# Cross-attention and quantized feed-forward on eight cores: where the second bias is added, what turns the last weight block, and the order of every engine's list

## The chip, the cores and the metric

One Trainium2 chip, eight cores, each with half a batch (1,024 rows of 512). The metric is the device time of the slowest core in microseconds, from its first to its last instruction with what lies around it.

## The reference, cut to what matters

```python
x = x + xattn(layernorm(x), ctx_1024, mask, Wq, bq, Wk, bk, Wv, bv, Wo, bo)    # x 4x2048x512, ctx 4x77x512
x = x + ffn(layernorm(x), w_fc, b_fc, w_proj, b_proj)

def ffn(x, w_fc, b_fc, w_proj, b_proj):            # w_fc 2048x512, w_proj 512x2048
    h = gelu(block_quant(x) @ block_quant(w_fc).T + b_fc)
    return block_quant(h) @ block_quant(w_proj).T + b_proj
# block_quant: each 32 neighbours share the exponent of their largest; mantissas are rounded to 3 bits
```

## The kernel before

Each core has eight tiles of 128 rows, in two groups of four. Every engine's work is a list written out by hand at the end of its block; an engine works its list strictly in order, and semaphores tie the lists together. SyncE's queue (SP) issues all loads, transposing transfers and stores, in its own order.

Weights. The two weight matrices come as four blocks each, `("wfc", 0)` to `("wfc", 3)` and `("wp", 0)` to `("wp", 3)`, 1 MB each, into a ring of three buffers. VectorE takes the maxima of the 32-blocks (`quant_max`, L1067), GpSimd makes a scale of them (`w_scale`, L349 and L351), VectorE adds and subtracts it (`quant_out`, L1092 and L1105). TensorE turns the bf16 values (`turn`, L741), two halves of a block, and ScalarE takes them out of PSUM (`turn_away`, L509). The last block, `("wp", 3)`, is turned by a transposing transfer instead (`wflip`, L262); `wp_turned` and `wp_rows` on TensorE know of it.

Attention. `job` on TensorE (L774 to L790) makes the keys of the context (`k`), their product with Wq (`keys`), the mean of the keys (`key_mean`), the values (`v`) and the turned rows (`xT0`, `xT1`); ScalarE takes them out. `centre_keys` on VectorE adds the mean. `scores`, the softmax (`scores_out`, `scores_max`, `exps`, `probs_divided`), `probs_turned`, `attend` and `attn_out` give x1, the attention's result with the residual. `warm` issues products whose results nobody reads.

Feed-forward. Layer norm's statistics (`ln2`), `normalize` on ScalarE, quantization of two tiles at once (`("x", 0)` to `("x", 3)`), then for each tile T two halves `fc(T, u)` of 8 products into PSUM that ScalarE has seeded with the first bias (`seed`, L581), `gelu` (L593), VectorE's maximum (`hid_max`, L1112), GpSimd's scale (`h_scales`, L362 and L364), VectorE's output (`hid_out`, L1121), the transposing transfer (`flip`, L257; tile 7 is turned by TensorE) and `proj(T, ...)`: 17 products (L931) in five quarters, 4, 4, 4, 4 and 1. `h_scales(n)` waits until `flip(n - 2)` has landed, since it writes into the same buffer. The 17th product takes the block sums (`block_sums`, L903) that undo the shift of the quantized values.

The second bias. ScalarE seeds the bank of `proj` with x1 (`proj_seed`, L554) and takes the result out (`projected`, L599), scaled by UNSCALE. The bias is added by one product ahead of the first quarter (L918): `bproj_part` holds it as three bf16 parts in rows 0, 64 and 96, made by `cut_bias` on ScalarE (L519) and `rest_of_bias` on GpSimd (L409) from three loads of one row.

## Time and profile before

| | us |
|---|---|
| median of 3 runs | 145.25 (144.54 to 145.68) |
| the profiled execution | 145.19 |
| its span, slowest core | 143.5 (cores 142.5 to 143.5) |
| busy, share of the span: TensorE | 128.9 (90%) |
| VectorE | 113.8 (79%) |
| ScalarE | 89.8 (63%) |
| GpSimd | 53.7 (37%) |
| HBM read | 16.37 MB |

The span runs from the core's first to its last instruction; all rows below are from one execution on the slowest core. Products are pipelined and the end of each is modelled, so two neighbouring rows of TensorE overlap. A row of idle time names what ended it. A share of the whole span averages over stages with different limits, which is why the rows further down go by stretches.

### The profile page before, as it was taken

What the parts mean: (1) busy time and instruction counts of PE and PEld (TensorE: products, weight loads), DVE (VectorE), ACT (ScalarE), POOL (GpSimd) and SP (SyncE); (2) the same over time, 40 slices, a digit from 0 to 9 for tenths busy, and PEclk for the clock granted to TensorE, in tenths of its full rate; (3) what the DMA queues carried; (4) which work ended last, traced back from release to release, by engine and by line L of the source; (5) the groups of instructions that cost most, each with busy time, mean ns of one, the idle gap of its engine ahead of it and who ended that gap; (6) DMA issues with size and microseconds to landing.
All of it is one profiled execution on the core that took longest, in us unless ns stands there. A gap on an engine that the chain in (4) does not pass through costs nothing.

```text
span 143.5 us, 2055 instructions; the slowest of 8 cores (142.5 to 143.5 us)
## 1 busy us (share of the span) xinstructions
PE 128.9 (90%) x758; PEld 73.7 (51%) x758; DVE 113.8 (79%) x127; ACT 89.8 (63%) x137; POOL 53.7 (37%) x61
## 2 busy tenths in 40 slices
PE   1995699999998999997789899999999999998990
PEld 0343535999997474584434254454444444444540
DVE  4549699897969988899998899999899699765000
ACT  3000401506834799999999999998997475635041
POOL 7030303998230498500749359005700326230000
PEclk9999559999999999999999999999999999999999
DMA  4999999999998995000000044726081666789003
GB/s 114 210 300 328 308 317 336 293 354 338 321 325 219 276 314 210 20 2 0 0 0 0 0 83 77 146 42 115 5 155 39 116 117 185 150 177 248 32 0 146
DMA packets 24935, 23.02 MB, mean 160 GB/s; under 512 B 18446, under 2 KB 18830, under 8 KB 24030
## 3 DMA queue, kind: packets, MB, share of 16 engines
q1 hardware_dynamic: 24926, 22.90, 58.2%
q8 instruction: 6, 0.10, 0.3%
q14 instruction: 3, 0.02, 0.1%
HBM read 16.37 MB, written 2.10 MB: 129 GB/s over the span
## 4 chain that ended last, share of the span: by engine, by line
PE 44%; ACT 22%; DMA 16%; DVE 8%; issue 3%; POOL 3%; SPq 2%; ACTq 0%; POOLq 0%
DMA hid<-in_WkT 8%; DMA hqT<-h_val 8%; PE fc_ps L878 7%; PE fc_ps L790 7%; PE attn_ps L829 6%; PE proj_ps L931 5%; DVE h_val L1121 5%; PE turn_ps L741 4%; ACT fc_ps L581 4%; PE attn_ps L810 3%; ACT hid L593 3%; ACT wpT L509 3%; PE attn_ps L931 3%; PE proj_ps L798 3%; PE fc_ps L778 2%
## 5 line engine op out<-in xcount | busy, mean ns | idle before, releaser
L878 PE MATMUL fc_ps<-wfcT,xqT 128*128 128x512 bf16 x128 | 29.7, 379 | 1.6 <-ACT fc_ps L581 1.4
L362 POOL TENSOR_SCALAR h_pow<-h_top 128x64 f32<-128x64 int16 x8 | 11.0, 1375 | 30.2 <-DVE h_top L1112 28.8
L1092 DVE SCALAR_TENSOR_TENSOR q_raw<-w_in,q_mid 128x2048 bf16<-128x2048 f32 x8 | 18.3, 2288 | 4.8 <-POOL q_mid L351 4.8
L1121 DVE SCALAR_TENSOR_TENSOR h_val<-hid,h_val 128x2048 bf16<-128x2048 f32 (+1 forms) x9 | 18.4, 2049 | 3.8 <-POOL h_val L364 3.8
L829 PE MATMUL attn_ps<-identb 128*128 128x512 bf16 x58 | 18.3, 474 | 3.0 <-DVE identb L1201 3.0
L878 PEld LDWEIGHTS fc_ps<-wfcT,xqT 128*128 128x128 bf16 x128 | 12.0, 98 | 17.4 <-issue 3.9
L593 ACT ACTIVATE hid<-fc_ps 128x1024 f32<-128x1024 f32 x16 | 16.3, 1020 | 6.9 <-PE fc_ps L878 6.8
L1112 DVE TENSOR_REDUCE h_top<-hid 128x64 f32<-128x2048 f32 x8 | 18.1, 2278 | 0.0
L581 ACT ACTIVATE fc_ps<-bfc 128x1024 f32<-128x1024 f32 x16 | 16.3, 1025 | 0.5 <-PE fc_ps L829 0.2
L931 PE MATMUL proj_ps<-wpT,hqT 128*128 128x512 bf16 x68 | 16.0, 379 | 0.6 <-DMA hqT<-h_val 0.6
L509 ACT ACTIVATE wfcT<-turn_ps 128x1024 bf16<-128x1024 bf16 x8 | 8.0, 1024 | 13.5 <-PE turn_ps L741 13.4
L931 PE MATMUL attn_ps<-wpT,hqT 128*128 128x512 bf16 x68 | 15.9, 379 | 0.0
L1067 DVE TENSOR_REDUCE q_top<-w_in 128x64 f32<-128x2048 f32 x7 | 15.8, 2277 | 0.0
L1105 DVE TENSOR_TENSOR q_val<-q_raw,q_mid 128x2048 bf16<-128x2048 bf16 (+1 forms) x12 | 13.5, 1127 | 0.4
L349 POOL TENSOR_SCALAR q_pow<-q_top 128x64 f32<-128x64 int16 x8 | 5.5, 689 | 20.5 <-DVE q_top L1067 15.5
L741 PE MATMUL turn_ps<-identb,q_val 128*128 128x128 bf16 x144 | 10.7, 219 | 2.6 <-DVE q_val L1105 2.0
L829 PEld LDWEIGHTS attn_ps<-identb 128*128 128x128 bf16 x58 | 6.8, 120 | 12.1 <-issue 6.1
L741 PEld LDWEIGHTS turn_ps<-identb,q_val 128*128 128x128 bf16 x144 | 9.2, 99 | 5.1 <-DVE q_val L1105 2.7
L931 PEld LDWEIGHTS proj_ps<-wpT,hqT 128*128 128x128 bf16 x68 | 6.6, 98 | 8.6 <-DMA hqT<-h_val 1.0
L931 PEld LDWEIGHTS attn_ps<-wpT,hqT 128*128 128x128 bf16 x68 | 6.6, 98 | 7.8 <-DMA hqT<-h_val 0.3
L810 PEld LDWEIGHTS attn_ps<-keysT,hid 128*128 128x128 f32 x64 | 7.7, 192 | 1.4 <-ACT x L543 1.1
L810 PE MATMUL attn_ps<-keysT,hid 128*128 128x77 f32 x64 | 7.9, 275 | 0.3 <-ACT x L543 0.3
(100 smaller groups left out, 197.4 us busy)
## 6 DMA issues: line engine op xcount, KB each, us to landing
w_in<-in_w_proj SPq DMA_DIRECT2D x4, 1024.0 KB, 15.3
w_in<-in_w_fc SPq DMA_DIRECT2D x3, 1024.0 KB, 10.3
xin<-in_x SPq DMA_DIRECT2D x2, 1024.0 KB, 16.6
out<-x SPq DMA_DIRECT2D x8, 256.0 KB, 3.2
w_in<-in_w_fc SPq DMA_DIRECT2D x4, 256.0 KB, 3.5
hid<-in_WkT SPq DMA_DIRECT2D x1, 1024.0 KB, 12.1
x<-in_WqN SPq DMA_DIRECT2D x1, 1024.0 KB, 10.8
x<-in_WvT SPq DMA_DIRECT2D x1, 1024.0 KB, 16.7
```

The lines of the kernel that those rows point to most:

```text
L581: nc.scalar.activation(fc_ps[u][:, :], bfc[:, u * HALF:(u + 1) * HALF], ACT.Copy, scale=1.0 / UNSCALE)\
L593: nc.scalar.activation(hid[T % HID_RING][:, u * HALF:(u + 1) * HALF], fc_ps[u][:, :], ACT.Gelu, scale=UNSCALE).then_inc(staged[u], 1)
L741: mm = nc.tensor.transpose(turn_ps[k % 2][:, j * P:(j + 1) * P], src[:, col:col + P], identb[:, :])
L810: mm = nc.tensor.matmul(attn_ps[:, t * S2:(t + 1) * S2], xT[g][:, t, c, :], keysT[:, c, :], start=(c == 0), stop=(c == KC - 1))
L829: return nc.tensor.matmul(bank[:, :], identb[:, :], identb[:, :].rearrange("p (o n) -> p o n", o=1).broadcast_to([P, E // P, P]), start=Tr ...
L878: mm = nc.tensor.matmul(fc_ps[u][:, j * E:(j + 1) * E], xqT[:, T, c, :], wfcT[:, c, cols], start=False, stop=(c == KC - 1), skip_group_che ...
L931: mm = nc.tensor.matmul(bank[:, :], hqT[:, T % HQT_RING, c, :], wpT[:, HC, :] if c == HC else wp_rows(c), start=False, stop=(c == HC), ski ...
L1067: nc.vector.tensor_reduce(q_top[:, slot, :], w_in[:, w % W_RING, :].rearrange("p (b j) -> p b j", j=BLK), AX.X, ALU.max, apply_absolute_va ...
L1092: nc.vector.scalar_tensor_tensor(out=q_raw[:, 0:blocks * BLK].rearrange("p (b j) -> p b j", j=BLK), in0=src, scalar=SHRINK, in1=mid[:, :, ...
L1105: nc.vector.tensor_tensor(q_val[:, slot, 0:blocks * BLK].rearrange(shape, j=BLK // 2, w=2), q_raw[:, 0:blocks * BLK].rearrange(shape, j=BL ...
L1112: nc.vector.tensor_reduce(h_top[:, n % 2, :], hid[n % HID_RING].rearrange("p (b j) -> p b j", j=BLK), AX.X, ALU.max, apply_absolute_value= ...
L1121: nc.vector.scalar_tensor_tensor(out=h_val[:, n % H_RING, b.start * BLK:b.stop * BLK].rearrange("p (b j) -> p b j", j=BLK), in0=hid[n % HI ...
```

## The change

1. `projected` moves from ScalarE to VectorE: one instruction takes the bank of `proj`, multiplies by UNSCALE and adds the bias, which one load spreads over all 128 rows (`bproj_rep`). The bias product on TensorE, `cut_bias`, `rest_of_bias`, three memsets and three one-row loads go.
2. The block `("wp", 3)` is turned by TensorE and taken out by ScalarE like the others; `wflip` goes.
3. The lists of all engines and of the loads have a new order. The rows of group 0 are loaded ahead of Wk, the context ahead of all; the turned rows of group 0 come ahead of the keys.

The diff, cut to its core (of ScalarE's list the part from the turns of the last block on):

```diff
 JOBS = [
-    ("k", 0), ("k", 1), ("k", 2), ("k", 3), ("key_bias", 0), ("keys", 0), ("xT0", 0), ("xT0", 1),
-    ("key_mean", 0), ("xT0", 2), ("xT0", 3), ("v", 0), ("v", 1), ("v", 2), ("v", 3), ("xT1", 0), ("xT1", 1),
-    ("xT1", 2), ("xT1", 3),
+    ("xT0", 0), ("xT0", 1), ("k", 0), ("k", 1), ("k", 2), ("k", 3), ("xT0", 2), ("xT0", 3), ("key_bias", 0),
+    ("keys", 0), ("key_mean", 0), ("v", 0), ("v", 1), ("v", 2), ("v", 3), ("xT1", 0), ("xT1", 1), ("xT1", 2),
+    ("xT1", 3),
 ]
...
-        bproj_rest = sb("bproj_rest", [P, E], F32)
-        bproj_part = sb("bproj_part", [P, E], BF16)
-        unscale_rows = sb("unscale_rows", [P, P], BF16)
+        bproj_rep = sb("bproj_rep", [P, E], F32)
...
-            def wflip(n):
-                i = PLACE["wp", n]
-                sp.wait_ge(q_done, i + 1)
-                sp.dma_start_transpose(wpT[:, n * KC:(n + 1) * KC, :].rearrange("p c (r f) -> p (c r) f", f=P),
-                                       q_val[:, i % Q_RING, :]).then_inc(w_flipped[n], 16)
 
...
-                    sp.wait_ge(rest_zeroed, 1)
-                    for r in PART_ROWS:
-                        sp.dma_start(bproj_rest[r:r + 1, :], b_proj.rearrange("(a n) -> a n", a=1)).then_inc(rest_in, 16)
+                    sp.dma_start(bproj_rep[:, :], b_proj.rearrange("(a n) -> a n", a=1).broadcast_to([P, E]))\
+                        .then_inc(proj_bias_in, 16)
...
+            load("ctx")
             load_part(0)
             load_part(1)
             load_part(2)
             load_part(3)
             load_weights(1)
-            load("ctx")
+            load_rows(0)
             load("wk")
-            load("bias")
             load_weights(2)
-            load_weights(3)
             load("columns")
             load("wq")
-            load_rows(0)
+            load_weights(3)
+            load("wv")
             load_weights(4)
-            load("wv")
             load("wo")
+            load("bo")
+            load_rows(1)
             load_weights(5)
-            load_rows(1)
-            load("bo")
             load("bfc")
             load_weights(6)
             load_weights(7)
             flip(0)
-            wflip(3)
+            load("bias")
             flip(1)
             flip(2)
+            store(0)
+            store(1)
             flip(3)
             flip(4)
-            store(0)
-            store(1)
             flip(5)
...
-            def rest_of_bias(n):
-
-                if n == 0:
-                    pool.wait_ge(rest_zeroed, 3)
-                pool.wait_ge(part_cut, n + 1)
-                need(pool, rest_less, n)
-                nc.gpsimd.tensor_tensor(bproj_rest[:, :], bproj_rest[:, :], bproj_part[:, :], ALU.subtract)\
-                    .then_inc(rest_less, 1)
-
...
-            def cut_bias(n):
-
-                if n == 0:
-                    act.wait_ge(rest_in, len(PART_ROWS) * 16)
-                    act.wait_ge(rest_zeroed, 3)
-                else:
-                    act.wait_ge(rest_less, n)
-                r = slice(PART_ROWS[n], P)
-                nc.scalar.activation(bproj_part[r, :], bproj_rest[r, :], ACT.Copy).then_inc(part_cut, 1)
-
...
-            def projected(T):
-                g, t = tile_of(T)
-                act.wait_ge(proj_done, T + 1)
-                nc.scalar.activation(x1[g][:, t, :], proj_banks[T % 2][:, :], ACT.Copy, scale=UNSCALE).then_inc(proj_out, 1)
...
             turn_away("wp", 2, 1)
+            normalize(2)
+            seed(3, 1)
+            turn_away("wp", 3, 0)
+            turn_away("wp", 3, 1)
             gelu(3, 0)
             seed(4, 0)
-            gelu(3, 1)
-            turn_away("x", 2, 0)
-            seed(4, 1)
             sums_away()
             proj_seed(1)
+            normalize(3)
+            turn_away("x", 2, 0)
+            gelu(3, 1)
+            seed(4, 1)
             gelu(4, 0)
...
-            normalize(3)
+            turn_away("x", 3, 0)
+            proj_seed(2)
             gelu(5, 0)
-            projected(0)
             seed(6, 0)
-            projected(1)
-            proj_seed(2)
-            proj_seed(3)
             gelu(5, 1)
-            turn_away("x", 3, 0)
             seed(6, 1)
-            gelu(6, 1)
             gelu(6, 0)
             seed(7, 0)
+            gelu(6, 1)
             seed(7, 1)
+            proj_seed(3)
             gelu(7, 1)
-            projected(2)
+            gelu(7, 0)
             proj_seed(4)
-            gelu(7, 0)
-            projected(3)
             proj_seed(5)
-            projected(4)
             proj_seed(6)
-            projected(5)
             proj_seed(7)
             turn_away("hid", 7, 0)
             turn_away("hid", 7, 1)
+            set_table(ACT.Gelu)
             turn_away("hid", 7, 2)
-            projected(6)
-            projected(7)
-            set_table(ACT.Gelu)
...
-                        if T == 0:
-                            pe.wait_ge(part_cut, len(PART_ROWS))
-                            pe.wait_ge(rest_zeroed, 3)
-                        nc.tensor.matmul(bank[:, :], unscale_rows[:, :], bproj_part[:, :], start=False, stop=False,
-                                         skip_group_check=True)
...
             warm(2)
             warm(2)
             warm(24)
-            turn("wfc", 0, 0)
-            turn("wfc", 0, 1)
-            job("k", 0)
             warm(7)
             warm(7)
+            turn("wfc", 0, 0)
+            job("xT0", 0)
+            job("xT0", 1)
+            turn("wfc", 0, 1)
             warm(6)
-            turn("wfc", 1, 0)
+            job("k", 0)
             warm(2)
             job("k", 1)
             job("k", 2)
             job("k", 3)
-            turn("wfc", 1, 1)
+            turn("wfc", 1, 0)
             warm(2)
             warm(2)
+            turn("wfc", 1, 1)
+            job("xT0", 2)
+            job("xT0", 3)
             job("key_bias", 0)
             job("keys", 0)
-            job("xT0", 0)
-            job("xT0", 1)
+            turn("wfc", 2, 0)
             job("key_mean", 0)
-            turn("wfc", 2, 0)
-            job("xT0", 2)
-            job("xT0", 3)
+            turn("wfc", 2, 1)
             warm(2)
-            scores(0, 0, 1)
-            turn("wfc", 2, 1)
-            turn("wfc", 3, 0)
-            scores(0, 2)
-            turn("wfc", 3, 1)
+            scores(0, 0)
             job("v", 0)
+            scores(0, 1, 2, 3)
             job("v", 1)
-            scores(0, 3)
             job("v", 2)
             job("v", 3)
+            ready_bank(0, 0)
             values()
+            job("xT1", 0)
             turn("wp", 0, 0)
-            ready_bank(0, 0)
-            job("xT1", 0)
             job("xT1", 1)
             job("xT1", 2)
+            turn("wfc", 3, 0)
             probs_turned(0)
-            turn("wp", 0, 1)
             ready_bank(1, 0)
             attend(0, 0)
             attend(0, 1)
+            turn("wp", 0, 1)
+            turn("wfc", 3, 1)
+            attend(0, 2)
+            attend(0, 3)
             ahead("xT1", 3, 5)
             job("xT1", 3)
-            attend(0, 2)
-            attend(0, 3)
-            scores(1, 0)
...
             attend(1, 0)
+            turn("wp", 2, 0)
+            fc(2, 0)
             attend(1, 1)
-            fc(2, 0)
+            fc(2, 1)
             attend(1, 2)
+            turn("wp", 2, 1)
             attend(1, 3)
-            fc(2, 1)
-            turn("wp", 2, 0)
-            turn("wp", 2, 1)
             fc(3, 0)
+            block_sums(0, 1)
+            proj(0, 0)
+            block_sums(2)
+            turn("wp", 3, 0)
+            turn("wp", 3, 1)
+            proj(0, 1, 2)
             fc(3, 1)
-            block_sums(0, 1)
-            proj(0, 0, 1, 2)
+            block_sums(3)
+            proj(0, 3, 4)
             turn("x", 2, 0)
-            block_sums(2, 3)
+            proj(1, 0, 1, 2)
             fc(4, 0)
-            proj(0, 3)
             fc(4, 1)
+            proj(1, 3, 4)
+            turn("x", 3, 0)
             fc(5, 0)
-            proj(1, 0)
-            proj(0, 4)
-            proj(1, 1, 2, 3, 4)
             fc(5, 1)
-            turn("x", 3, 0)
-            proj(2, 0, 1, 2)
+            proj(2, 0, 1)
+            fc(6, 0)
             fc(6, 1)
-            fc(6, 0)
-            proj(3, 0, 1, 2)
-            proj(2, 3, 4)
+            proj(2, 2, 3)
+            fc(7, 0)
+            proj(2, 4)
             fc(7, 1)
-            proj(3, 3, 4)
-            fc(7, 0)
-            proj(4, 0, 1, 2, 3)
-            proj(5, 0)
-            proj(4, 4)
-            proj(5, 1, 2, 3, 4)
+            proj(3, 0, 1, 2, 3, 4)
+            proj(4, 0, 1, 2, 3, 4)
+            proj(5, 0, 1, 2, 3, 4)
+            proj(6, 0, 1, 2)
             turn("hid", 7, 0)
-            proj(6, 0, 1, 2, 3, 4)
             turn("hid", 7, 1)
-            proj(7, 0, 1, 2)
+            proj(6, 3, 4)
+            proj(7, 0, 1)
             turn("hid", 7, 2)
-            proj(7, 3, 4)
+            proj(7, 2, 3, 4)
...
+            def projected(T):
+                g, t = tile_of(T)
+                dve.wait_ge(proj_done, T + 1)
+                if T == 0:
+                    dve.wait_ge(proj_bias_in, 16)
+                nc.vector.scalar_tensor_tensor(out=x1[g][:, t, :], in0=proj_banks[T % 2][:, :], scalar=UNSCALE,
+                                               in1=bproj_rep[:, :], op0=ALU.mult, op1=ALU.add).then_inc(proj_out, 1)
...
             quant_out("wfc", 0)
             quant_max("wfc", 1)
             quant_out("wfc", 1)
+            ln1_bn(0, 0, 1, 2)
             quant_max("wfc", 2)
+            ln1_bn(0, 3)
+            ln1_aggr(0)
+            quant_out("wfc", 2)
             quant_max("wfc", 3)
-            quant_out("wfc", 2)
+            centre_keys()
             quant_out("wfc", 3)
-            ln1_bn(0, 0, 1)
-            centre_keys()
-            ln1_bn(0, 2, 3)
-            ln1_aggr(0)
             quant_max("wp", 0)
-            quant_out("wp", 0)
             scores_out(0)
             scores_max(0)
             scores_live(0)
+            quant_out("wp", 0)
+            ln1_bn(1, 0)
+            values_out()
+            ln1_bn(1, 1, 2, 3)
+            ln1_aggr(1)
             quant_max("wp", 1)
-            ln1_bn(1, 0, 1)
-            values_out()
-            ln1_bn(1, 2)
+            ln2(0)
             quant_out("wp", 1)
-            ln2(0)
-            ln1_bn(1, 3)
             ln2_shift(0)
-            ln1_aggr(1)
             ln2(1)
             quant_max("x", 0)
             ln2_shift(1)
...
             quant_out("x", 1)
             quant_max("wp", 2)
             quant_max("wp", 3)
+            quant_out("wp", 2)
             hid_max(0)
-            quant_out("wp", 2)
+            hid_max(1)
+            hid_out(0)
             ln2(2)
-            hid_out(0)
-            hid_max(1)
+            quant_out("wp", 3)
             ln2_shift(2)
-            quant_out("wp", 3)
+            hid_out(1)
             quant_max("x", 2)
+            ln2(3)
             x_scale(2)
             quant_out("x", 2)
-            hid_out(1)
+            ln2_shift(3)
             hid_max(2)
-            ln2(3)
-            hid_max(3)
-            ln2_shift(3)
-            hid_out(2)
             quant_max("x", 3)
             x_scale(3)
+            hid_out(2)
             quant_out("x", 3)
+            projected(0)
+            projected(1)
+            hid_max(3)
+            hid_max(4)
             hid_out(3)
-            hid_max(4)
+            hid_max(5)
             hid_out(4)
-            hid_max(5)
             hid_max(6)
+            projected(2)
             hid_out(5)
             hid_out(6)
+            projected(3)
             hid_max(7)
+            projected(4)
             hid_out(7)
+            projected(5)
+            projected(6)
+            projected(7)
```

## Rows read from the trace of the kernel before

**Rows 1.** The page's 40 slices of 3.59 us: granted clock and DMA share, tenths
```profile
PEclk9999559999999999999999999999999999999999
DMA  4999999999998995000000044726081666789003
```
**Rows 2.** Windows: us, busy PE, PEld, DVE, ACT, POOL, granted clock, DMA share, GB/s
```profile
20.00:40.00 20.00, 19.95 (x172) 16.61 (x169) 18.24 (x19) 8.94 (x16) 12.27 (x9) 0.95 1.00 323
40.00:60.00 20.00, 18.98 (x124) 12.96 (x124) 17.41 (x31) 14.47 (x33) 10.78 (x11) 1.00 0.77 236
66.00:90.00 24.00, 21.79 (x108) 10.04 (x109) 22.80 (x22) 23.75 (x37) 14.23 (x11) 1.00 0.13 24
90.00:110.00 20.00, 20.00 (x107) 9.56 (x105) 19.32 (x21) 19.13 (x24) 4.84 (x5) 1.00 0.43 83
```
**Rows 3.** The chain that ended last, in order of time: start, us, what
```profile
15.94 1.96 PE fc_ps L790 x8
...
29.07 0.85 PE fc_ps L790 x8
29.92 3.57 PE fc_ps L778 x32
...
115.17 4.79 DMA hqT<-h_val
...
120.10 1.95 POOL h_pow L362
...
125.12 6.53 DMA hqT<-h_val
...
131.69 3.84 PE proj_ps L931 x17
```
**Rows 4.** Groups of instructions: count, busy, mean ns, idle before them
```profile
L409 POOL TENSOR_TENSOR bproj_rest<-bproj_rest,bproj_part 128x512 f32<-128x512 f32 x2 | 4.4, 2210 | 0.1
...
L509 ACT ACTIVATE wpT<-turn_ps 128x1024 bf16<-128x1024 bf16 x6 | 6.0, 1012 | 1.1 <-PE turn_ps L741 1.1
...
L599 ACT ACTIVATE x<-attn_ps 128x512 f32<-128x512 f32 x4 | 2.4, 596 | 1.9 <-PE attn_ps L931 1.9
...
L1173 DVE TENSOR_TENSOR vals<-proj_ps,bo_rep 77x512 f32<-77x512 f32 x1 | 0.7, 687 | 0.3 <-PE proj_ps L798 0.3
...
L519 ACT ACTIVATE bproj_part<-bproj_rest 128x512 bf16<-128x512 f32 x1 | 0.6, 622 | 0.0
```
**Rows 5.** Timeline of VectorE: start, us, instruction, idle time before it
```profile
28.86 2.29 DVE L1092 SCALAR_TENSOR_TENSOR q_raw<-w_in,q_mid 128x2048 bf16<-128x2048 f32 x1 [0.54 <-POOL q_mid L351]
31.19 2.06 DVE L1105 TENSOR_TENSOR q_val<-q_raw,q_mid 128x2048 bf16<-128x2048 bf16 x1
...
35.26 0.48 DVE L1143 TENSOR_TENSOR keysT<-keysT,fc_ps 128x308 f32<-128x308 f32 x1 [0.81 <-PE fc_ps L790]
...
41.03 2.29 DVE L1092 SCALAR_TENSOR_TENSOR q_raw<-w_in,q_mid 128x2048 bf16<-128x2048 f32 x1 [1.29 <-POOL q_mid L351]
...
68.36 4.47 DVE L1067 TENSOR_REDUCE q_top<-w_in 128x64 f32<-128x2048 f32 x2
...
112.85 2.29 DVE L1121 SCALAR_TENSOR_TENSOR h_val<-hid,h_val 128x2048 bf16<-128x2048 f32 x1 [1.39 <-POOL h_val L364]
```
**Rows 6.** Issues of loads, start and us; then sizes, us to landing
```profile
27.09 0.38 SPq L246 DMA_DIRECT2D w_in<-in_w_proj  x1
27.51 1.23 SPq L250 DMA_DIRECT2D xin<-in_x  x1
...
w_in<-in_w_proj SPq DMA_DIRECT2D x1, 1024.0 KB, 14.9
xin<-in_x SPq DMA_DIRECT2D x1, 1024.0 KB, 19.9
```
**Rows 7.** Timelines of ScalarE and GpSimd: first keys taken out; half a scale pair
```profile
23.10 0.33 ACT L470 ACTIVATE kT<-fc_ps,bk_col 128x77 f32<-128x77 f32 x1 [7.01 <-DMA bv_col<-in_bv]
...
50.26 0.44 POOL L349 TENSOR_SCALAR q_pow<-q_top 128x64 f32<-128x64 int16 x1
```

More of the change, by code:

```diff
@@ L66 @@
 UNITS = [
-    ("wfc", 0, 0), ("wfc", 0, 1), ("wfc", 1, 0), ("wfc", 1, 1), ("wfc", 2, 0), ("wfc", 2, 1), ("wfc", 3, 0),
-    ("wfc", 3, 1), ("wp", 0, 0), ("wp", 0, 1), ("wp", 1, 0), ("x", 0, 0), ("wp", 1, 1), ("x", 1, 0),
-    ("wp", 2, 0), ("wp", 2, 1), ("x", 2, 0), ("x", 3, 0), ("hid", 7, 0), ("hid", 7, 1), ("hid", 7, 2),
+    ("wfc", 0, 0), ("wfc", 0, 1), ("wfc", 1, 0), ("wfc", 1, 1), ("wfc", 2, 0), ("wfc", 2, 1), ("wp", 0, 0),
+    ("wfc", 3, 0), ("wp", 0, 1), ("wfc", 3, 1), ("wp", 1, 0), ("x", 0, 0), ("wp", 1, 1), ("x", 1, 0),
+    ("wp", 2, 0), ("wp", 2, 1), ("wp", 3, 0), ("wp", 3, 1), ("x", 2, 0), ("x", 3, 0), ("hid", 7, 0),
+    ("hid", 7, 1), ("hid", 7, 2),
 ]
@@ L434, in _ @@
             w_scale("wfc", 2)
-            w_scale("wfc", 3)
-            rest_of_bias(0)
             mask_bias(0)
             rstd_1(0)
+            w_scale("wfc", 3)
             w_scale("wp", 0)
             probs_divided(0)
+            mask_bias(1)
             w_scale("wp", 1)
-            mask_bias(1)
-            rest_of_bias(1)
             rstd_2(0)
+            rstd_2(1)
             rstd_1(1)
-            rstd_2(1)
             probs_divided(1)
@@ L607, in _ @@
             turn_away("wfc", 0, 0)
+            job_away("xT0", 0)
             turn_away("wfc", 0, 1)
+            job_away("xT0", 1)
             job_away("k", 0)
-            turn_away("wfc", 1, 0)
-            cut_bias(0)
             job_away("k", 1)
@@ L629, in _ @@
             job_away("v", 3)
-            turn_away("wfc", 3, 0)
+            attn_seed(0, 0)
             exps(0)
-            turn_away("wfc", 3, 1)
+            turn_away("wfc", 2, 1)
+            job_away("xT1", 0)
             turn_away("wp", 0, 0)
-            job_away("xT1", 0)
-            attn_seed(0, 0)
             probs_out(0)
@@ L638, in _ @@
             attn_seed(0, 1)
+            turn_away("wfc", 3, 0)
+            attn_out(0, 0)
+            attn_out(0, 1)
+            attn_seed(0, 2)
             job_away("xT1", 2)
-            attn_out(0, 0)
-            attn_seed(0, 2)
-            attn_out(0, 1)
             attn_seed(0, 3)
             turn_away("wp", 0, 1)
-            job_away("xT1", 3)
+            turn_away("wfc", 3, 1)
             attn_out(0, 2)
             attn_out(0, 3)
+            job_away("xT1", 3)
             normalize(0)
             seed(0, 0)
+            normalize(1)
             seed(0, 1)
-            normalize(1)
             turn_away("wp", 1, 0)
@@ L656, in _ @@
             gelu(0, 0)
+            gelu(0, 1)
             seed(1, 0)
-            gelu(0, 1)
-            attn_seed(1, 0)
             probs_out(1)
@@ L662, in _ @@
             turn_away("x", 1, 0)
+            gelu(1, 0)
+            attn_seed(1, 0)
             attn_seed(1, 1)
-            gelu(1, 0)
             seed(2, 0)
             gelu(1, 1)
+            seed(2, 1)
             attn_out(1, 0)
@@ L1098, in quant_out @@
                     kind2, n2 = QUANT[i - Q_RING]
[L1099 to L1102 removed]
+                    dve.wait_ge(turned, UNIT[kind2, n2, TURNS_OF[kind2] - 1] + 1)
                 shape = "p (b j w) -> p b j w"
```

60 lines of the change are left out of this document (15 added, 45 removed).

## The prediction

> **What bounds the kernel now.** I read the slices of the page first, then the windows by stage, then the chain of waits, and last the timelines of VectorE and GpSimd along that chain. The slices show a DMA share of 9 from the second to the fourteenth slice (3.6 to about 50 us), and TensorE's granted clock at 0.5, its 1.2 GHz level, in the fifth and sixth slice, behind two stretches in which TensorE had stood still, waiting for VectorE's first block and for Wk; elsewhere it is at 2.4 GHz [rows 1]. The windows show three engines close to full at once: VectorE is busy 18.24 of 20 us and 17.41 of 20 us in 20 to 60, ScalarE 23.75 of 24 us and 19.13 of 20 us in 66 to 110, TensorE 20.00 of 20 us in 90 to 110 [rows 2]. So no single engine sets the end; a list's order does, by what waits behind what. The chain says where: it passes from the load of Wk through TensorE and ScalarE, and from 102 us on it runs through VectorE's work on x(3) and hid(3), the transposing transfer of tile 4, GpSimd, VectorE, the transfer of tile 6, and 8.3 us of products behind it (131.69 to about 140) [rows 3].
>
> **The parts that can be priced alone.** TensorE: eight products of the bias at 0.216 us each, their start-to-start distance (17 products in 3.84 us, of which the last counts 0.38), go: -1.7 us; sixteen turns of the last weight block, 0.45 us for each eight, come: +0.9 us. Its work falls by 0.8 us [rows 3, 4]. Only one of these eight products lies behind the wait for tile 6; the turn of hid 7, half 0, which before ran ahead of that wait, takes its place, so the 8.3 us of the tail stay as they are. ScalarE: eight evictions of 0.59 us and three cuts of 0.62 us go, two evictions of 1.01 us come: -4.6 us, of which in 66 to 110 only the cut and two evictions, 1.8 us, against 2.0 us that come: there it stays as full as it was [rows 2, 4]. GpSimd loses its two subtractions of 2.2 us [rows 4]. VectorE gets eight new instructions that the trace doesn't show. From below they cost the 0.59 us that ScalarE needs for the same tile, from above the 0.69 us of the instruction nearest in kind, the values taken out of PSUM with a second input from SBUF, 512 long. I take 0.69 (same engine), 0.63 where one follows another: +5.1 us, five of them (3.3 us) ahead of the quantization of the last tile, three behind [rows 4]. At the end of the kernel it is 0.1 us more than ScalarE's. The bias's own load moves out of the full stretch and is waited for only by the first of them, some 15 us later.
>
> **The front, up to VectorE's two maxima of the weight blocks wp 2 and 3 (68.36 us before) [rows 5].** First what becomes later. The context is issued ahead of the first weight part, one issue of 0.50 us: +0.5. The rows of group 0, 1.15 MB, now come ahead of Wk; between Wk, in at 15.9 when its first product starts, and wp 1, issued at 27.09 and in 14.9 us later, 8.15 loads of 1,024 KB landed in 26.1 us, 3.2 us each. I take 3.4 to be careful, and the order of the list gives rows at 15.5, Wk 19.2, wfc 2 at 22.8, Wq 26.1, wfc 3 at 29.4, wp 0 at 36.3, Wo 39.5, rows of group 1 at 44, wp 1 at 47.5 [rows 3, 6]. Wk's lateness is hidden, since ScalarE takes the first keys out only when the small columns are in (23.1 us before [rows 7]), and as many bytes stand ahead of them now.
>
> Then what becomes earlier. In 28 to 41 us VectorE stood idle 0.54 us for the scales of wfc 3, 0.81 us for the mean of the keys, 1.29 us for the scales of wp 0, and one subtraction took 2.06 instead of 1.23 us while GpSimd did a subtraction of the bias: 3.5 us [rows 4, 5]. The new list puts the statistics of the rows between the maximum and the output of wfc 2, the centred keys between those of wfc 3, and the scores between those of wp 0; what is left is about 0.9 us for wfc 3 (scale pair 1.3 us, centring 0.45). That is -2.6. I walked the list through at the durations of the rows: wfc 1 done at 20.9, maximum of wfc 2 to 25.1, its output to 29.9, maximum of wfc 3 to 32.1, output to 37.0, maximum of wp 0 to 39.2, scores to 40.7, output of wp 0 to 44.1, where before both had been done at 46.1. The scores are ready for this: Wq at 26.1 gives the keys by 29.9 (3.57 us [rows 3]), their mean by 31.4, four scores by 37.4. With scores 4 us earlier, values and probabilities come before VectorE asks for them, and the 1.2 us that it idled between 46 and 60.5 (part of the 2.59 in that window [rows 2]) go: -1.2. I add 0.3 for wfc 2, which lands just as it is asked for. Sum: 0.5 - 2.6 - 1.2 + 0.3 = -3.0, so 65.4 instead of 68.36. These are single steps from rows, but five loads (wfc 2, wfc 3, wp 0, rows 1, wp 1) are in by less than 0.8 us before they are needed. Rows of group 1 came 5.4 us behind wp 1 before (42.0 to 47.4), not 3.4 [rows 6]. For that I keep +1.0 us of the gain back.
>
> **The middle, to the output of hid(4) (115.16 before).** VectorE's list has more ahead of it: the maximum of hid(5), 2.2 us, and two of the new instructions, 1.25 us. Against it stand 2.8 us of idle time in that stretch, 1.39 of it just before hid(4)'s output, where VectorE waited for the scales [rows 5]; with a maximum always one tile ahead GpSimd's pair of 0.45 and 0.65 us is covered, and I count 0.7 us left (hid's first tile waits for ScalarE). 46.8 us become 46.8 + 3.45 - 2.1 = 48.1: +1.3.
>
> **Hid(4) to hid(6).** Before: transfer 4.79 us, scale pair 2.8 us with its starts, output 2.30 us, 9.9 us in all [rows 3]. The scale waits for the transfer to free its buffer; VectorE meanwhile does the maximum of hid(6), one new instruction and the output of hid(5), 5.1 us. The first scale took 1.95 us instead of 0.45 because it started while VectorE's output of hid(5) ran (119.45 to 121.73), and ended 0.3 us behind it. Now it would start 4.95 us behind hid(4) with the output ending at 5.1: 0.45 us as a bound from below, 1.95 from above, and the step takes 8.5 or 9.9 us. I take 8.5, because the long row ends with VectorE's instruction and not after a length of its own: -1.4. The Trainium skill, "SBUF — State Buffer", section "Who interferes with whom", says that the later of two such instructions is held until the first is done when VectorE has two inputs in SBUF and GpSimd reads it; by that the step is the 8.5 us, by the plain length of the row it would be 9.9 and the total 1.4 us higher. For the new instructions the row of GpSimd at 50.26, 0.44 us while VectorE took the values out of PSUM, shows no such hold [rows 7].
>
> **The tail.** Tile 6's transfer took 6.53 us against 4.79 of tile 4, beside the stores of tiles 2 and 3, which stay behind it in the queue. I take 6.53 again, 4.5 as lower bound (-2.0). Then 8.3 us and the last eviction, +0.1.
>
> Sum: -3.0 + 1.0 + 1.3 - 1.4 + 0.1 = -2.0 us against the 145.19 us of the profiled execution (span 143.5), 143.2 us; the median of the runs shown is 145.25, the same within 0.1. Two checks. TensorE: behind fc(3,0), which ended at 87.0, it has 52.3 us of work before and 51.5 after; reached at about 84 it could end at 135.5, so some 2.5 us of waits are still free against 137.9. ScalarE's seeds for tiles 2, 4 and 5 now wait for VectorE (it holds gelu(5,0) and all behind it if the first new instruction is late): by the walk that one is done 1.7 us ahead of the seed. Tile 5's seed comes behind hid(6)'s output, but its products (3.7 us) fit into the transfer of tile 6.
>
> **Rivals.** (a) The loads bind the front: one of the five arrives 2 us after its need, or group 1's rows and wp 1 at the old spacing add up. For it: DMA is full until 50 us. Against it: the bytes ahead of each were counted. The remaining gain of 2.0 goes: 145.2 us. Chance 0.20. (b) VectorE is the bound all through: the 2.1 us of idle that the middle was to remove stays in other places, since every list is new. 145.3 us. Chance 0.08. (c) Slower, by one mechanism: the centred keys stand in VectorE's list between maximum and output of wfc 3, so a late mean of the keys holds all of VectorE. If TensorE, which now waits for Wk until 19.2, is granted 1.2 GHz for the keys of the context (1.96 us for a job of eight before, 0.85 at full clock [rows 3]), the four jobs take 7.8 instead of 3.5 us, the mean ends at 35.3 with the key product at full clock and at 38.8 with that at half too, against 32.1: 3.2 to 6.7 us of stall, 146.4 to 149.9, middle 147.8. It cancels the gain from a mean at 34.1 and is slower by over 1% from 35.6. For it: the clock did fall at 15 us before. Against it: TensorE now has transposes of rows and 14 warming products in front. Chance 0.15. (d) Better than forecast: no load is late and tile 6's transfer takes 4.5 us: 140.2 to 142.2; part of the forecast's side.
>
> **Numbers.** Forecast's side (with d) 0.57, a 0.20, b 0.08, c 0.15. About 1% is what a measurement of this kernel can tell from no change. Faster by over 1% (under 143.8): 0.56, the forecast's side but for its upper edge; same: 0.27, nearly all of a and b; slower (over 146.7): 0.17, c and a little of a. Likeliest 143.2, its own range 141.5 to 144.2; the range for all, 141.0 to 146.9, holds a and b and the near end of c.
>
> **What would show it.** VectorE's pair of maxima of wp 2 and 3 at 65 to 67 us; the centring without over 1 us of idle before it; granted clock 1.0 from 22 us on; new instructions at 0.63 to 0.69 us; output of hid(4) ending at 113 to 115; that of hid(6) 8.5 us behind; TensorE's last product at about 138. Maxima at 68 or later make the forecast wrong in its largest term.

## The result, and the profile after

| | before | after |
|---|---|---|
| median of 4 runs each, us | 145.03 (144.54 to 145.68) | 147.74 (147.32 to 147.92) |
| the profiled execution | 145.19 | 147.64 |
| its span, slowest core | 143.5 (cores 142.5 to 143.5) | 145.9 (cores 139.4 to 145.9) |

The ratio is 1.0177 (95%: 1.0139 to 1.0215): the kernel became slower, and the time lies outside the predicted range of 141.0 to 146.9. Every ratio here compares only executions within 1.5% of their kernel's fastest in which neither die of the chip fell behind the other; medians and ranges are over all executions.

The spans of the single cores say more than the median. Seven of eight cores became faster than any core of before, one became 2.4 us slower than its slowest, and the slowest is the time. This is the list of cores in the profiled execution after, with the mean granted clock of TensorE:

```profile
core 0: 142.4 us, clock 0.988
core 1: 140.6 us, clock 0.996
core 2: 140.7 us, clock 0.976
core 3: 141.2 us, clock 0.996
core 4: 139.4 us, clock 0.998
core 5: 142.4 us, clock 0.974
core 6: 141.6 us, clock 0.985
core 7: 145.9 us, clock 0.965
```

Core 7 has the lowest clock and the longest span. The same holds for the other three executions: the slowest core took 146.2, 146.1 and 145.6 us at 0.953, 0.953 and 0.965, on cores 2, 2 and 1, while every core at 0.995 or more took 138.7 to 141.2.

From here on two cores of this one execution are compared: core 7, which made the time, and core 4, undisturbed. First core 7's busy times, granted clock and DMA share over 40 slices, which answer to [rows 1] and to the table of before:

```profile
PE 130.4 (89%) x766; PEld 76.3 (52%) x766; DVE 116.4 (80%) x135; ACT 85.1 (58%) x128; POOL 45.1 (31%) x56
...
PEclk9999985579999999999999999999999999999999
DMA  4999999999999980000000039340093356798111
```

The clock's fall stands in the sixth to ninth slice (18 to 33 us), and no longer in the fifth and sixth. By windows (us, busy PE, PEld, DVE, ACT, POOL, granted clock, DMA share, GB/s), to compare with [rows 2]:

```profile
20.00:22.00 2.00, 2.00 (x13) 1.72 (x13) 2.00 (x3) 0.00 (x0) 0.00 (x0) 0.68 0.88 248
22.00:30.00 8.00, 8.00 (x44) 6.88 (x44) 7.88 (x13) 1.28 (x5) 4.46 (x3) 0.50 0.99 329
30.00:34.00 4.00, 4.00 (x34) 4.00 (x32) 2.10 (x1) 3.05 (x5) 0.00 (x0) 0.88 1.01 340
34.00:40.00 6.00, 5.88 (x60) 5.56 (x59) 2.51 (x2) 1.45 (x2) 2.87 (x4) 1.00 1.01 332
```

From 22 to 30 us TensorE ran at 0.50, its 1.2 GHz level, and was busy all through; VectorE, busy 7.88 of 8 us until then, was busy 2.51 of the 6 us from 34 to 40. The timeline of TensorE on core 7 (start, us, instruction, idle time before it) shows what it did ahead of the fall and what the fall cost:

```profile
16.29 1.46 PE L778 MATMUL attn_ps<-identb 128*128 128x512 bf16 x6
19.66 1.09 PE L739 MATMUL fc_ps<-ctx_in,hid 128*128 128x77 f32 x8 [1.91 <-DMA hid<-in_WkT]
20.58 0.93 PE L778 MATMUL attn_ps<-identb 128*128 128x512 bf16 x2
21.30 5.24 PE L739 MATMUL fc_ps<-ctx_in,hid 128*128 128x77 f32 x24
...
27.19 1.91 PE L778 MATMUL attn_ps<-identb 128*128 128x512 bf16 x4
...
32.06 3.74 PE L727 MATMUL fc_ps<-kT,x 128*128 128x77 f32 x32
```

and on core 4:

```profile
19.72 1.09 PE L739 MATMUL fc_ps<-ctx_in,hid 128*128 128x77 f32 x8 [1.86 <-DMA hid<-in_WkT]
20.64 0.59 PE L778 MATMUL attn_ps<-identb 128*128 128x512 bf16 x2
21.07 2.80 PE L739 MATMUL fc_ps<-ctx_in,hid 128*128 128x77 f32 x24
...
24.16 1.03 PE L778 MATMUL attn_ps<-identb 128*128 128x512 bf16 x4
...
27.20 3.74 PE L727 MATMUL fc_ps<-kT,x 128*128 128x77 f32 x32
```

Both cores stood still for Wk, 1.91 and 1.86 us, and both did the first job of keys in 1.09 us. Then the other 24 products took 5.24 us on core 7 and 2.80 on core 4, the four warming products 1.91 and 1.03, and the product of the keys with Wq began 4.86 us later. What waits for it is `centre_keys` on VectorE. Core 7:

```profile
37.49 0.47 DVE L1070 TENSOR_TENSOR keysT<-keysT,fc_ps 128x308 f32<-128x308 f32 x1 [5.39 <-PE fc_ps L739]
...
70.13 4.47 DVE L997 TENSOR_REDUCE q_top<-w_in 128x64 f32<-128x2048 f32 x2
```

Core 4:

```profile
32.88 0.47 DVE L1070 TENSOR_TENSOR keysT<-keysT,fc_ps 128x308 f32<-128x308 f32 x1
...
65.48 4.47 DVE L997 TENSOR_REDUCE q_top<-w_in 128x64 f32<-128x2048 f32 x2
```

The stall of 5.39 us, which core 4 doesn't have, is still there 33 us later: the two maxima, the end of the forecast's front, begin at 70.13 instead of 65.48, 4.65 us apart, and the spans differ by 6.5 us. Behind the maxima the two cores differ by 1.9 us (75.8 against 73.9 us to the end). The transfer of tile 6 has 0.56 of that, 6.52 and 5.96. The rest is a second loss, at full clock. On core 7 the transfer of tile 0 takes 5.87 us, and TensorE waits for it ahead of the first products of `proj`; the turns of the last weight block and the last block sums stand behind these, ScalarE takes both out late and normalizes x(3) late, and VectorE waits for that. TensorE and VectorE on core 7:

```profile
91.16 1.02 PE L862 MATMUL proj_ps<-wpT,hqT 128*128 128x512 bf16 x4 [1.26 <-DMA hqT<-h_val]
...
100.99 1.25 DVE L983 TENSOR_REDUCE q_top<-xn 128x32 f32<-128x1056 f32 x1 [1.25 <-ACT xn L533]
```

and on core 4, where neither waits:

```profile
85.15 1.02 PE L862 MATMUL proj_ps<-wpT,hqT 128*128 128x512 bf16 x4
...
95.00 1.24 DVE L983 TENSOR_REDUCE q_top<-xn 128x32 f32<-128x1056 f32 x1
```

Six of the eight cores, 0, 1, 3, 5, 6 and 7, have this pair of waits, 1.26 to 1.41 us on TensorE and 1.25 to 1.44 on VectorE. On them the transfer of tile 0 took 5.87 to 6.05 us, on core 2 4.80. Before, VectorE waited 0.39 to 0.40 us for x(3) on every core.

A third loss, of the clock again, stands on other cores. Cores 2, 5 and 6 lost the clock in slices between 67 and 75 us, where TensorE waits first for the probabilities and then for ScalarE's seed. Core 6:

```profile
66.98 0.63 PE L773 MATMUL proj_ps<-ident,sc 128*77 128x128 f32 x4 [0.60 <-POOL sc L387]
67.45 0.61 PE L690 MATMUL turn_ps<-identb,q_val 128*128 128x128 bf16 x8
69.29 3.55 PE L827 MATMUL fc_ps<-wfcT,xqT 128*128 128x512 bf16 x8 [1.23 <-ACT fc_ps L544]
```

Core 4 has the same two waits of 0.60 and 1.23 us, yet its eight products take 1.89 us; on cores 2 and 5 they take 3.46 and 3.36. From the maxima to the end core 4 needs 73.9 us, cores 0, 1 and 3 with the wait for tile 0 alone 75.4, 75.5 and 76.1 (core 3's transfer of tile 6 took 6.76), core 2 with the fall of the clock alone 75.5, and cores 5 and 6 with both 77.0 and 76.7.

Last the end of the chain on core 7 (start, us, what), which answers to the lower part of [rows 3]:

```profile
118.74 4.45 DMA hqT<-h_val
...
123.33 0.69 POOL h_pow L349
...
127.09 6.52 DMA hqT<-h_val
...
133.75 2.75 PE proj_ps L862 x12
```

and the new instruction, on VectorE of the same core:

```profile
120.83 0.68 DVE L1126 SCALAR_TENSOR_TENSOR x<-proj_ps,bproj_rep 128x512 f32<-128x512 f32 x1
...
142.24 0.69 DVE L1126 SCALAR_TENSOR_TENSOR x<-attn_ps,bproj_rep 128x512 f32<-128x512 f32 x1 [3.03 <-PE attn_ps L862]
```

### The profile page after: what moved, and what is told of

Same layout as the page of the kernel before. It is cut to its first block, busy times and chain, and to the rows that moved or that the text cites. A ratio compares the mean times of both kernels' runs of the same rounds, so it can differ in the third digit from the quotient of the medians.

```text
span 145.9 us, 2066 instructions; the slowest of 8 cores (139.4 to 145.9 us)
## 1 busy us (share of the span) xinstructions
PE 130.4 (89%) x766; PEld 76.3 (52%) x766; DVE 116.4 (80%) x135; ACT 85.1 (58%) x128; POOL 45.1 (31%) x56
## 4 chain that ended last, share of the span: by engine, by line
PE 33%; DMA 22%; DVE 20%; ACT 15%; issue 6%; SPq 3%; POOL 1%; POOLq 0%; DVEq 0%
DMA hqT<-h_val 12%; DMA hid<-in_WkT 10%; PE fc_ps L739 8%; DVE h_top L1039 6%; DVE h_val L1048 5%; PE proj_ps L862 5%; PE turn_ps L690 4%; ACT hid L556 3%; ACT fc_ps L544 3%; PE attn_ps L862 3%; PE proj_ps L747 2%; PE fc_ps L727 2%; DVE q_raw L1022 2%; PE attn_ps L759 2%; PE attn_ps L778 2%
## 5 line engine op out<-in xcount | busy, mean ns | idle before, releaser
L778 PE MATMUL attn_ps<-identb 128*128 128x512 bf16 x58 | 17.4, 455 | 2.0 <-DVE identb L1136 2.0
L349 POOL TENSOR_SCALAR h_pow<-h_top 128x64 f32<-128x64 int16 x8 | 7.6, 955 | 29.2 <-DVE h_top L1039 22.4
L690 PE MATMUL turn_ps<-identb,q_val 128*128 128x128 bf16 x160 | 12.8, 228 | 1.1 <-ACT wpT L482 0.7
L690 PEld LDWEIGHTS turn_ps<-identb,q_val 128*128 128x128 bf16 x160 | 11.1, 104 | 4.8 <-issue 3.1
L1032 DVE TENSOR_TENSOR q_val<-q_raw,q_mid 128x2048 bf16<-128x2048 bf16 (+1 forms) x12 | 12.7, 1057 | 0.4
L778 PEld LDWEIGHTS attn_ps<-identb 128*128 128x128 bf16 x58 | 6.3, 114 | 9.6 <-issue 3.9
L378 POOL TENSOR_TENSOR rstd<-var,consts 128x2 f32<-128x2 f32 x4 | 6.8, 1700 | 10.2 <-DVE var L1113 10.2
L482 ACT ACTIVATE wpT<-turn_ps 128x1024 bf16<-128x1024 bf16 x8 | 8.0, 1019 | 0.7 <-PE turn_ps L690 0.7
```

The source lines that it names most:

```text
L482: nc.scalar.activation(dst, src, ACT.Copy).then_inc(turned_out, 1)
L690: mm = nc.tensor.transpose(turn_ps[k % 2][:, j * P:(j + 1) * P], src[:, col:col + P], identb[:, :])
L778: return nc.tensor.matmul(bank[:, :], identb[:, :], identb[:, :].rearrange("p (o n) -> p o n", o=1).broadcast_to([P, E // P, P]), start=Tr ...
L1032: nc.vector.tensor_tensor(q_val[:, slot, 0:blocks * BLK].rearrange(shape, j=BLK // 2, w=2), q_raw[:, 0:blocks * BLK].rearrange(shape, j=BL ...
```

## The experiments

The theory: the new order is worth what was forecast, or more, where the clock holds; the time is that of the one core in eight on which TensorE's wait for Wk is followed by 1.2 GHz. Rivals: the bias on VectorE or the turns on TensorE cost it; the gain in the front is not there; the fall at 70 us counts as much. "To the end" is a core's span less the start of the two maxima, in the profiled execution; in before it is 74.5 to 75.4 us on all cores. The kernel before ran again beside each set of experiments, and the ratios are to these runs: its medians were 145.48 us (experiments 1, 3, 4 and 5), 145.56 (2, 6, 7 and 9) and 145.28 (8 and 10).

**1. Eight more filling products ahead of the keys.**

```diff
             turn("wfc", 0, 1)
-            warm(6)
+            warm(14)
             job("k", 0)
```

> The changed kernel with eight more warming products (14 instead of 6) ahead of the first keys, so that TensorE doesn't stand still for 1.5 to 1.9 us while it waits for Wk. Theory (a core whose TensorE is granted 1.2 GHz from 20 to 30 us is late with the mean of the keys, VectorE's centring waits 5.4 us for it, and the slowest of the eight cores is the time): no core at a granted 0.5 between 20 and 30 us, VectorE idle under 0.8 us before the centring on every core, slowest span 142.5 or less, time 144.0 to 144.8, some 3 us under the changed kernel. Rival (VectorE's added work or the new order of the loads is what costs): unchanged, 147.3 to 147.9.

Measured: 143.39 us (142.99 to 145.31), ratio to before 0.983 (0.980 to 0.987). Between 22 and 60 us no core is below full clock, and the 24 products of the keys take 2.80 us on all. On core 0 (span 138.9) the gap is closed:

```profile
16.15 3.18 PE L778 MATMUL attn_ps<-identb 128*128 128x512 bf16 x14
19.17 1.07 PE L739 MATMUL fc_ps<-ctx_in,hid 128*128 128x77 f32 x8
...
20.51 2.80 PE L739 MATMUL fc_ps<-ctx_in,hid 128*128 128x77 f32 x24
```

Eight products that compute nothing take 4.3 us off, 147.74 to 143.39, and put the kernel where the forecast had it (143.2), on the other side of before; that is better than the 144.0 to 144.8 expected. The least core is no faster than core 4 of after (138.9, 139.4): the filling pays only where the clock would fall. What was expected of the idle time at the centring, under 0.8 us on every core, missed: on three cores the clock still fell in the slices from 14 to 21 us, and these waited 1.09 to 1.89 us for the mean. The profiled execution, 145.31 us, is the longest of the four (the others took 142.99 to 143.40). Its slowest core, 3, was at 0.5 to 0.6 in two slices from 61 to 68 us and has the wait for tile 0 too, 1.37 us; it took 76.3 us to the end against 73.2 to 73.8 on five cores that have neither. Cores 5 and 7, with the wait alone, took 75.0 and 74.4.

**2. No filling products there at all.** `warm(6)` goes, nothing else.

> The changed kernel without the six warming products ahead of the first keys: TensorE stands still some 3.2 us for Wk instead of 1.9. Theory (what TensorE does ahead of the keys decides on which cores the keys run at 1.2 GHz): more cores at 0.5 somewhere from 18 to 30 us than one of eight, centring late by 3 us or more on several, time 147.3 to 149. Rival (the eight products of e1 helped by something else than the clock): keys on all cores as fast as in e1, 143 to 144.

Measured: 148.98 us (148.69 to 151.08, 5 runs), ratio 1.023 (1.018 to 1.028). In the profiled execution, the longest, six of eight cores make the keys at the lower clock, and VectorE stands idle 3.34 to 4.89 us on them before it centres the keys. In the other four executions seven or all eight cores have a mean clock under 0.98, where after has two to four. Core 1, the slowest of the profiled execution (149.4 us), reads as core 7 of after did, with the first job slowed too, since its clock was at 0.5 from 15 us on, ahead of the wait:

```profile
21.56 1.96 PE L739 MATMUL fc_ps<-ctx_in,hid 128*128 128x77 f32 x8 [2.17 <-DMA hid<-in_WkT]
23.32 1.06 PE L778 MATMUL attn_ps<-identb 128*128 128x512 bf16 x2
24.17 5.24 PE L739 MATMUL fc_ps<-ctx_in,hid 128*128 128x77 f32 x24
```

Core 0 stood still 2.26 us for Wk, did the first job in 1.09 us and the 24 products in 5.24. Core 4 stood still longer, 2.56 us, and its 24 products took 2.80; its span is 138.2. With no, six and fourteen products the time is 148.98, 147.74 and 143.39. This settles the cause of the front's loss: the lists and loads are the same, only what TensorE does ahead of Wk differs. It also shows that a wait alone doesn't decide it on a given core.

**3. Also fill the waits at 67 to 70 us.** On top of the first: three products ahead of `probs_turned(1)`, and `ready_bank(0, 1)` with six products instead of one, moved from ahead of `fc(0, 0)` to ahead of `fc(1, 0)`.

> As e1, and TensorE's two waits at 66 to 70 us (0.60 and 1.23 us, behind which three cores were granted 1.2 GHz and fc(1,0) took 3.55 instead of 1.89 us) are filled with three and six products. Theory: no core at 0.5 there either, all spans 139 to 141.5, time 142.5 to 143.5. Rival (the clock at 70 us is not what separates 139.4 from 141 to 142 us among the cores): as e1. Second rival (fillers come in the way of fc(1,0) on the cores that had no low clock): spans of the best cores up by 0.5 us or more.

Measured: 143.87 us (142.86 to 144.76), ratio 0.985 (0.979 to 0.991). No core's clock falls behind 22 us, and the spans lie within 139.0 to 141.7, but the time is that of the first, above the 142.5 to 143.5 expected. To the end it is 73.3 to 74.4 us. So the second place is worth nothing that these runs can tell once the first is filled; in after it was hidden behind core 7. In the profiled execution of the first only core 3 had fallen there.

**4. The bias alone: before, with the bias on VectorE** (part 1 of the change, old order, the last block by transfer).

```diff
+            projected(0)
             quant_max("x", 3)
...
             quant_out("x", 3)
+            projected(1)
...
             hid_max(6)
+            projected(2)
             hid_out(5)
+            projected(3)
             hid_out(6)
```

> The kernel before with one part of the change: VectorE adds the second bias as it takes the products out; the bias product, the three cuts and two subtractions are gone, the last weight block is still turned by a transfer, and the lists are the old ones but for the eight instructions put into VectorE's. Theory (VectorE's 0.69 us each fit into its waits of 0.40, 1.39, 1.07 and 1.39 us behind 103 us, and the bias product was 1.7 us of TensorE): 144.3 to 145.5. Rival (VectorE is the bound, its five instructions ahead of the last output come on top): 147 to 148.5.

Measured: 146.06 us (145.19 to 146.94, 10 runs), ratio 1.003 (0.999 to 1.007). That is above the 144.3 to 145.5 expected and under the rival's 147. To the end 75.2 to 75.4 on seven cores, 0.5 more than before. VectorE's added work, eight instructions at 0.6 to 0.7 us, goes almost wholly into waits that were there.

**5. The turns alone: before, with TensorE turning the last block.**

```diff
-            wflip(3)
...
+            turn("wp", 3, 0)
+            turn("wp", 3, 1)
             turn("x", 2, 0)
```

> The kernel before with the other part: TensorE turns the last weight block (sixteen turns, 0.9 us) and ScalarE takes it out (two of 1.0 us), ahead of the turn of x(2); no transfer. Theory (TensorE and ScalarE both full from 66 to 110 us, so the 0.9 and 2.0 us come nearly whole): 145.5 to 147. Rival (the transfer held SyncE's queue and the engines' way to the transposes of tiles 0 and 1, so that its loss pays for the turns): 144.5 to 145.2.

Measured: 147.97 us (147.91 to 152.5), ratio 1.015 (1.012 to 1.019). The cost is more than expected (145.5 to 147). To the end 77.2 to 77.8, some 2.5 us more than before on every core alike. The waits are on core 7, TensorE first:

```profile
95.72 0.61 PE L743 MATMUL turn_ps<-identb,q_val 128*128 128x128 bf16 x8 [1.12 <-ACT wpT L509]
```

ScalarE and VectorE behind it:

```profile
94.56 1.93 ACT L509 ACTIVATE wpT<-turn_ps 128x1024 bf16<-128x1024 bf16 x2
...
104.48 1.50 ACT L570 ACTIVATE xn<-x,shift,rstd 128x512 f32<-128x512 f32 x2
...
106.02 1.25 DVE L1057 TENSOR_REDUCE q_top<-xn 128x32 f32<-128x1056 f32 x1 [2.57 <-ACT xn L570]
```

The two evictions, 1.93 us together, hold up ScalarE, and VectorE waits 2.57 us for the normalized x(3). In before it waited 0.40 us there:

```profile
103.60 1.25 DVE L1053 TENSOR_REDUCE q_top<-xn 128x32 f32<-128x1056 f32 x1 [0.40 <-ACT xn L570]
```

**6. Both parts in the old order.** Experiments 4 and 5 in one kernel.

> Both parts of the change in the kernel before, without the new order: VectorE adds the bias, TensorE turns the last block. Theory (parts cost what they cost alone, +0.5 of e3 and +2.4 of e4, and the new order is worth some 4 us where the clock stays up, as e1 is at 143.4): 147.5 to 148.5. Rival (ScalarE's lost evictions make room for the two new ones, so that both together cost less than the second alone): 145.5 to 147.

Measured: 147.77 us (147.27 to 147.92), ratio 1.015 (1.012 to 1.019). To the end 77.1 to 78.3. Together the parts cost what the turns cost alone (147.97, 77.2 to 77.8 to the end); the 0.5 us of the bias doesn't show on top. Against this kernel the new lists bring 4.4 us if the clock is held (143.39) and nothing if it isn't (147.74).

**7. The first kernel with the last block turned by the transfer again.**

> The kernel of e1 (changed kernel, 14 warming products ahead of the first keys), but the last weight block is turned by a transfer again; VectorE still adds the bias, all lists stay new. Theory (TensorE's sixteen turns and ScalarE's two evictions cost 2.4 us in the old lists, e4, since both engines are full there): 141.2 to 142.5, 1 to 2 us under e1's 143.4. Rival (the new lists have room for the turns, ScalarE having lost its evictions): 143.0 to 143.8, same as e1.

Measured: 143.31 us (141.93 to 144.23), ratio 0.982 (0.972 to 0.992), the same as the first. To the end 73.5 to 74.4, the first's undisturbed cores 73.2 to 73.8. The turns that cost 2.5 us in the old lists cost nothing in the new ones that the time shows; the gain expected of the transfer missed. One trace of them is left: core 6 here waits 1.32 us for tile 0 as six cores of after did, but VectorE then waits 0.42 us for x(3) and not 1.25 to 1.44, with no turns behind tile 0's products.

**8. The new front alone.** Experiment 4 with the loads and all lists of after up to the maxima, and 14 filling products.

> The kernel of e3 (old lists, bias on VectorE, last block turned by a transfer) with the new order of loads and of all lists up to VectorE's maxima of wp 2 and 3, and 14 warming products ahead of the first keys; from there on the old lists. Theory (the front is worth 3 us and the rest of the new order 1 to 2: from the maxima to the end e3 took 75.2 us, e1 73.5): maxima at 65.2 to 67 us, slowest span 140.5 to 142, time 143.0 to 144.5. Rival (the front's gain is lost in the old middle lists, and the new middle is what matters): 145 to 146.

Measured: 145.40 us (144.60 to 146.17, 10 runs), ratio 0.999 (0.996 to 1.003): missed, and in the rival's range. Two reasons. The slowest core of the profiled execution, core 2, has its maxima at 68.94; its clock was at 0.5 to 0.6 from 14 to 22 us, in spite of the filling, and it centred late:

```profile
36.29 0.48 DVE L1092 TENSOR_TENSOR keysT<-keysT,fc_ps 128x308 f32<-128x308 f32 x1 [1.58 <-PE fc_ps L746]
```

The other cores reach the maxima at 65.07 to 68.50; the median of all eight is 66.5, 1.6 us ahead of before's 68.1. And to the end all need 75.3 to 76.1, as in experiment 4. So the front alone takes 1.6 us off a typical core and less off the slowest. The larger part is the new middle with the turns in it: to the end the medians of the cores are 77.4 us in experiment 6 and 73.7 in experiment 1, 3.7 of the 4.4 us between those two.

**9. Is before's own fall worth anything?** Before, with eight and six more filling products (`warm(32)`, and `warm(6)` ahead of the first keys).

> The kernel before with the stretch filled in which its clock falls on all eight cores: 32 instead of 24 warming products at the start, six more ahead of the first keys. Theory (there the fall at 14 to 21 us costs nothing, because the columns of the key bias come at 23 us and VectorE is the bound): clock 1.0 through on most cores, time the same, 144.8 to 145.8. Rival (holding the clock up is worth some microseconds in any version, and the changed kernel isn't better by its order): 143.5 or less.

Measured: 145.86 us (144.70 to 150.70, 10 runs), ratio 1.000 (0.997 to 1.004). The clock is 1.0 up to 55 us on all cores, the time is the same: in the profiled execution of before all cores fall together between 11 and 22 us, and nothing waits for it, since ScalarE takes the first keys out only at 23.10 us [rows 7]. The profiled execution here is the longest of the ten, 150.70 us: its core 7 fell to 0.5 from 56 to 63 us and has a span of 149.0, the others 141.5 to 143.5.

**10. The best found:** experiment 7 with `warm(28)` for `warm(24)` at the start and `warm(12)` ahead of the keys.

> The kernel of e5 with the filling divided otherwise: four more warming products at the very start (TensorE then has no wait before the first turn), twelve instead of fourteen ahead of the first keys. Theory (the falls at 16 to 20 us that some cores of e1 still showed came behind that first wait, and cost 1 to 2 us through fillers that themselves ran at 1.2 GHz): 142.0 to 143.2. Rival (what is left is the spread of the loads among the cores): as e5, 143.0 to 143.8.

Measured: 142.90 us (142.31 to 144.04, 6 runs), ratio 0.985 (0.981 to 0.989). On no core did the clock fall ahead of 64 us; on three it did in a slice between 64 and 75. It is 4.8 us faster than after, and no different from experiments 1 and 7 by what these runs can tell.

## Why the prediction was wrong, point by point

**The step that failed** is in the front's sum: it let the keys run at full clock behind TensorE's wait for Wk (mean of the keys by 31.4 us) and so put VectorE's stall at the centring at nothing. On core 7, which made the time, the 24 products behind the first job took 5.24 us for 2.80, the mean ended at 37.44, VectorE stood idle 5.39 us, and the maxima began at 70.13, 1.8 us later than before and not 2.0 earlier.

The forecast knew this mechanism as rival (c): keys at 1.2 GHz, mean at 35.3 to 38.8, a stall of 3.2 to 6.7 us, time 146.4 to 149.9, middle 147.8. Mechanism and size hold; that 147.74 falls on the middle is in part luck, as the stall left core 7's maxima 4.65 us behind core 4's, all of core 4 was 2.1 us shorter than forecast, and core 7 lost 1.9 us more behind the maxima. The rival got a chance of 0.15, against it "TensorE now has transposes of rows and 14 warming products in front". That looked at what ran ahead and not at the pause: behind the last of them TensorE stands still 1.9 us. And it weighed one core. The time is that of the slowest of eight, and if one core in eight falls in each execution, the rival is the result each time. (The other three executions have no trace; their slowest cores had mean clocks of 0.953 to 0.965, which fits.) All rows ahead of the prediction were from one core of before, where all eight fall nearly together, and that hid the difference.

**The front** (-3.0, maxima at 65.4): six of eight cores have them at 64.90 to 65.48. Core 0 is at 67.04, where the block wfc 2 came late and VectorE stood idle 1.94 us for it; that is rival (a) on one core. The 1.0 us kept back for loads was not needed on the six.

**The middle** (+1.3, 48.1 us): on core 4 hid(4)'s output ended at 112.83, 47.35 us behind 65.48, 0.8 less than forecast. On cores 0, 1, 3 and 7, which wait for tile 0, it took 48.6 to 48.7, 0.5 more: there a part of the idle time that the forecast had removed came back in another place, ahead of x(3). **Hid(4) to hid(6)** (8.5 us): 8.35 on core 4 (112.83 to 121.18), 8.4 on core 7. GpSimd's first instruction took 0.69 us on core 7, from 123.33, and ended 0.3 us behind VectorE's output of hid(5) (121.43 and 2.28 long), as it did before; it is 0.45 alone. The Trainium skill, "SBUF — State Buffer", section "Who interferes with whom", has the later of the two held until the first is done, and by that rule, too, the step was 8.5 us; the trace agrees. **Tile 6's transfer**: 6.52 on core 7 as forecast, 5.96 on core 4. **The tail**: products began at 133.75, the last ended at 142.22, 8.5 us for 8.3. **The new instruction**: 0.68 to 0.69 us, as priced. On core 4 all this comes to a span of 139.4, 2.1 us under the 141.5 that the forecast of 143.2 meant: 0.9 of the 1.0 kept back, 0.8 in the middle, 0.15 in the step to hid(6) and 0.57 in tile 6's transfer, less 0.3 spread over the tail. Core 4 is the fastest of the eight, so this is what the new order can give and not what a typical core got.

**A cost that the new order hid.** The turns of the last block were costed as TensorE's work (-0.8 with the bias products gone) with ScalarE "as full as it was". Experiment 5 shows 2.5 us for them where ScalarE's list has no room, experiment 7 nothing in the time where the new list gives it, but on six cores of after they came late behind tile 0's products, and VectorE waited 1.25 to 1.44 us. The cost hangs on the order, and the forecast put no price on the order's failing to make room. Of rival (b) the first half, VectorE the bound all through, fell: experiment 4 adds 5.4 us of work to it for 0.5 us. The second half, idle time that stays in other places, came true on these six cores.

**What stays open.** Why, of two cores with the same pause of 1.9 us, one keeps its clock, what brings the single falls between 56 and 82 us in experiments 1, 2, 8, 9 and 10, and why the transfer of tile 0 takes 5.87 to 6.05 us on six cores of after and 4.80 on core 2; no run here took these apart. Nor is the clock all that is left: in experiment 10 core 5, at 1.000, reached the maxima at 67.43 and has a span of 141.7, core 3, at 1.000 too, 65.40 and 139.0. If all eight cores went like core 4 of after, 139.4 and the 1.7 us that lie around the span would make 141.1, an estimate; the best kernel is at 142.9.

## What to carry to other kernels

Read the spans and clocks of all cores before the rows of one: with eight cores a mishap that strikes one core in eight is the time. When a reordering makes TensorE wait for a load ahead of work that another engine is queued behind, fill the pause with products that nobody reads; here that gave 4.3 us. A fall of the clock is priced by who waits for the products it slows, so look for that before spending on it: a fall on all eight cores cost nothing before the change (experiment 9), one on a single core 5.39 us of VectorE's time after it. And see what stands in a list behind the wait for a transfer: with the turns and block sums behind tile 0's, VectorE lost 1.25 to 1.44 us on the six cores where that transfer was long, and nothing on core 4.

## What the runs showed of the hardware that was not expected

The granted clock differs between cores that run the same instructions. In one execution of after it fell in the slices from 14 to 21 us on cores 0, 2 and 5, from 18 to 33 on core 7, and ahead of 60 us on cores 1, 3, 4 and 6 not at all, behind pauses of 1.9 us on cores 4 and 7 alike. In experiment 2 a pause of 2.56 us left core 4 at full clock and one of 2.26 us did not leave core 0 there. And six filling products less, in one profiled execution each, take the keys at 1.2 GHz from one core in eight to six.
